# First units of a state-space scan reordered: inputs at once, extremes ahead of the setup, C rows first, and products of zeros on TensorE

### What is the reference?

```python
# x: (32, 750, 64); three state-space layers, halved in time between them; then attention and experts (not touched)
def _ssm_layer(x, A_log, Dp, W_dbc, W_dt, b_dt):
    A = -jnp.exp(A_log)
    dbc = jnp.einsum('ble,ce->blc', x, W_dbc)
    delta, Bm, Cm = jnp.split(dbc, [DT_RANK, DT_RANK + N_STATE], axis=-1)
    delta = jax.nn.softplus(jnp.einsum('blr,er->ble', delta, W_dt) + b_dt)
    dA = jnp.exp(delta[..., None] * A)
    dBx = (delta * x)[..., None] * Bm[:, :, None, :]
    _, hs = jax.lax.associative_scan(combine, (dA, dBx), axis=1)
    y = jnp.einsum('blen,bln->ble', hs, Cm)
    return y + Dp * x
...
h = _L0_tok_ref(x, ...)
h = h + _L0_attn_ref(_layernorm(h), ...)
h = h + _L0_ffn_ref(_layernorm(h), ...)
```

### Which lines change?

The small parameter columns are loaded by a transfer of their own ahead of the others, and the four input parts of phase 0 are asked for at once. The delta rows of units 0 and 1 and the extremes of phase 0 are made ahead of the setup products, in another PSUM bank. Short products of zeros run on TensorE at places where it waits. In period -2 the mixed product of unit 0 is ahead of the picks and VectorE's product follows them; the C rows are picked, made and spread first, one slot per transfer with a semaphore of its own. The work of periods -1 and 0 is regrouped. A tensor `wZ` that nothing reads is no longer computed.

```diff
@@ transfers (SyncE, and ScalarE's queue) @@
-        first = [(packed[:, :], a["packed"]), (wtok[:, :, :], a["w_tok"]), (AT[:, :, :], a["alogT"])]
+        SMALL = slice(PACK_AT[4], PACK_AT[8])
+        first = [(packed[:, PACK_AT[8]:], a["packed"][:, PACK_AT[8]:]), (packed[:, 0:PACK_AT[4]], a["packed"][:, 0:PACK_AT[4]]),
+                 (wtok[:, :, :], a["w_tok"]), (AT[:, :, :], a["alogT"])]
...
+                def first_c_rows():
+                    w = unit(0)[2]
+                    for j, done in enumerate((c0_d, c_d[0])):
+                        for b in range(2):
+                            sp.dma_start(Ct[0][64 * b:64 * b + 64, j, 0:w],
+                                         rowsd[i, 2 * b + j:2 * b + j + 1, 0:w].to_broadcast([64, w])).then_inc(done, 16)
...
-            load(0)
-            sp.wait_ge(params_in, PARAMS)
-            for i in range(1, 4):
+            for i in range(4):
                 load(i)
...
+            act.dma_start(packed[:, SMALL], a["packed"][:, SMALL]).then_inc(small_in, 16)
             for dst, src in first:
                 act.dma_start(dst, src).then_inc(params_in, 16)
             act.preload_act_table_set("natural_log_exp_and_others")
+            rows_out(0)
+            rows_out(1)
             act.wait_ge(params_in, PARAMS)
@@ TensorE @@
+            def idle_products(count):
+
+                for _ in range(count):
+                    pe.matmul(bank[7][:, 0:128], wqkv[:, 0:128], wqkv[:, 128:256], start=True, stop=True)
...
                 if s is not None:
                     pe.wait_ge(rw_a, EVENT_AT[n + 1])
-                    extreme_rows(s).then_inc(dec_p, 1)
                     extremes_row(s)
                     extremes_spread(s)
+                    idle_products(5)
                     bounds_transposed(s)
+                    idle_products(2)
                     ranks(s)
+                    pe.wait_ge(setup_v, SETUP_V)
                     quadratic(s)
+                    mixed(0)
                     picks(s)
                     pe.wait_ge(dec_v, s * DECV + DECV)
-                if nxt:
+                    rows(made_in(-1)[0])
+                    weighted_b(0, 0)
+                    summed(0)
+                    weighted_b(0, 1)
+                    rows(made_in(0)[0])
+                if nxt and n >= 0:
                     weighted_b(n + 1, 0)
...
+            pe.wait_ge(zeroed, 1)
+            idle_products(9)
+            pe.wait_ge(w0_v, 1)
+            rows(0)
+            rows(1)
+            extreme_rows(0, bank[5], 0)
+            idle_products(4)
+            extreme_rows(0, bank[5], 1).then_inc(dec_p, 1)
             pe.wait_ge(params_in, PARAMS)
@@ ScalarE @@
                 if s is not None:
-                    softplus(n + 2, 0)
+                    softplus(0, 0)
                     bounds(s)
+                    act.wait_ge(setup_v, SETUP_V)
                     exponents(s)
-                    softplus(n + 2, 1)
+                    softplus(0, 1)
                     fast_weights(s)
-                    softplus(n + 2, 2)
+                    softplus(0, 2)
                     onehot_of(s)
+                    softplus(1, 0)
                     spread_weights(s)
                 if n == -1:
-                    decay(n + 1, 0)
+                    rows_out(made_in(-1)[0])
+                    decay(0, 0)
+                    softplus(1, 1)
+                    decay(0, 1)
+                    rows_out(made_in(0)[0])
+                    softplus(1, 2)
+                    return
@@ VectorE @@
+                if n == -1:
+                    load(0, 0)
+                    recur(0, 0)
+                    by_delta(0)
+                    output(0)
+                    load(0, 1)
+                    recur(0, 1)
+                    return
+                if n == 0:
+                    product(1)
+                    read(0, 0)
+                    read(0, 1)
+                    by_delta(1)
+                    extremes(p)
+                    output(1)
+                    extremes_of_row(p)
+                    return
...
                 if s is not None:
-                    extremes(s)
-                    extremes_of_row(s)
                     lowest(s)
                     smallest_delta(s)
                     classes(s)
                     ranked_and_quadratic(s)
+                    last_setup()
                     picks(s)
+                    product(0)
...
```

More of the change, by code:

```diff
@@ L32 @@
 QKVW = 216
-SETUP_V = 3
+SETUP_V = 4
 NE, HID = 16, 128
@@ L130, in program @@
         wCT = sb("wCT", [64, LAYERS, 128])
-        wZ = sb("wZ", [128, LAYERS, 128])
         w0pm = sb("w0pm", [128, LAYERS, 34])
@@ L213, in features_bank, with rows_bank @@
             return (bank[2], bank[3], attended(n), bank[4 if n % 2 else 5])[f]
+        def rows_bank(k):
+            return bank[1 if k == 1 else 0]
         def of_heads(t, at, count):
@@ L233, in program @@
         params_in = sem("params_in")
+        small_in = sem("small_in")
+        w0_v = sem("w0_v")
         later_in = sem("later_in")
@@ L249, in program @@
         c_d, s_d = ([sem(f"{k}_d{i}") for i in range(2)] for k in "cs")
+        c0_d, rs0_a = sem("c0_d"), sem("rs0_a")
         dec_v, dec_p, dec_a = sem("dec_v"), sem("dec_p"), sem("dec_a")
@@ L406, in landed @@
             def landed(k):
+                if EVENTS[k][0] == 0:
+                    sp.wait_ge(c0_d, 32)
                 for m, sems in zip(EVENTS[k], (c_d, s_d)):
@@ L444, in spread_rows @@
                 if c_of == 0:
-                    c_rows(c_of)
+                    first_c_rows()
                 if c_of is not None and c_of >= Z_OF:
@@ L538, in x_ready, with extreme_rows @@
                     pe.wait_ge(x_in[n - 3], 16)
-            def extreme_rows(p):
+            def extreme_rows(p, dst=bank[0], part=None):
                 l, c, U = PHASES[p]
                 w = WIDTH[l] // 2
-                for n in range(UB[p], UB[p + 1]):
+                turns = range(2 * U) if part is None else range(4 * part, 4 * part + 4)
+                for n in range(UB[p] + turns[0] // 2, UB[p] + turns[-1] // 2 + 1):
                     x_ready(n)
-                for i in range(2 * U):
+                for i in turns:
                     at = 2 - 2 * (i // 4)
-                    mm = pe.matmul(bank[0][32 * (i % 4):32 * (i % 4) + 32, 0:w], w0pm[:, l, at:at + 32],
+                    mm = pe.matmul(dst[32 * (i % 4):32 * (i % 4) + 32, 0:w], w0pm[:, l, at:at + 32],
                                    xcols(l, c + i * w, w), start=(i < 4), stop=(i >= 2 * U - 4))
@@ L554, in rows @@
                 c_of, s_of = EVENTS[k]
-                after(pe, rw_a, k)
+                if k > 1:
+                    after(pe, rw_a, k)
                 if c_of is not None and c_of >= Z_OF:
@@ L560, in rows @@
                     p, _, w, x = unit(c_of)
-                    pe.wait_ge(sel_a, p + 1)
+                    if c_of == 0:
+                        pe.wait_ge(rs0_a, 1)
+                    else:
+                        pe.wait_ge(sel_a, p + 1)
                     for c in range(2):
@@ L568, in rows @@
                     for c in range(2):
-                        mm = pe.matmul(bank[0][64 + 32 * c:96 + 32 * c, 0:w // 2], w0pm[:, l, 2:34],
+                        mm = pe.matmul(rows_bank(k)[64 + 32 * c:96 + 32 * c, 0:w // 2], w0pm[:, l, 2:34],
                                        x[:, w // 2 * c:w // 2 * c + w // 2], start=True, stop=True)
@@ L680, in period @@
                     extremes_spread(NP - 1)
-                if here and not new:
+                if n > 0 and not new:
                     weighted_b(n, 1)
@@ L690, in period @@
                     pe.wait_ge(dec_v, p * DECV + (3, 8)[q - 1])
-                for e in made_in(n)[:1 if k == 1 else None]:
-                    rows(e)
-                if nxt and (not new or q == 0) and k != 1:
+                if n > 0:
+                    for e in made_in(n)[:1 if k == 1 else None]:
+                        rows(e)
+                if nxt and (not new or q == 0) and k != 1 and n > -1:
                     summed(n + 1)
@@ L739, in period @@
                     extremes_row(NP - 1)
-                elif n + 2 < UNITS and k != 1:
+                elif n + 2 < UNITS and k != 1 and n > -2:
                     mixed(n + 2)
@@ L994, in _ @@
             mm.then_inc(setup_p, 1)
-            pe.wait_ge(setup_v, 2)
+            pe.wait_ge(setup_v, 1)
             for l in range(LAYERS):
@@ L998, in _ @@
             mm.then_inc(setup_p, 1)
-            pe.wait_ge(setup_v, SETUP_V)
             pe.wait_ge(zeroed, 2)
@@ L1086, in spread_weights, with rows_of_c @@
                 act.wait_ge(dec_v, p * DECV + DECV)
-                for j in range(STATIC):
[L1088 to L1092, removed]
+                def rows_of_c():
+                    for b in range(2):
+                        blk = slice(64 * b, 64 * b + 64)
```

(72 more changed lines are left out.)

### What did one profiled run look like?

One profiled execution on the slowest core, in us unless ns is written; L12 is line 12 of the kernel. 1 busy time (PEld: TensorE's weight loads), 2 busy tenths in 40 slices (PEclk: granted clock), 3 DMA queues, 4 the chain that ended last, 5 costly groups with the idle time before them and its releaser, 6 DMA issues.

```text
span 754.2 us, 11942 instructions
## 1 busy us (share of the span) xinstructions
PE 678.5 (90%) x3858; PEld 341.6 (45%) x3858; DVE 531.5 (70%) x844; ACT 434.7 (58%) x795; POOL 442.0 (59%) x410
## 2 busy tenths in 40 slices
PE   5689999998999998755998888979999999999997
PEld 2345444444545454323666666744343434444342
DVE  2399899998989999696458888447673645637271
ACT  1688777868878785742566666446362534435260
POOL 1388777787778777673666666336163544536150
PEclk9799999999999999795799999689999999999999
DMA  4356554455434643225000000099275272618100
GB/s 136 115 153 156 152 149 116 120 128 135 110 92 123 150 119 93 59 65 113 1 2 2 4 7 5 1 195 211 42 156 121 63 157 48 150 35 178 34 1 20
DMA packets 30061, 70.06 MB, mean 93 GB/s; under 512 B 4564, under 2 KB 20136, under 8 KB 29608
## 3 DMA queue, kind: packets, MB, share of 16 engines
q1 hardware_dynamic: 29688, 68.58, 38.5%
q10 hardware_dynamic: 304, 0.63, 0.2%
HBM read 66.77 MB, written 2.43 MB: 92 GB/s over the span
## 4 chain that ended last, share of the span: by engine, by line
PE 45%; DVE 5%; ACT 3%; DMA 1%; issue 1%; POOL 0%; SPq 0%; DVEq 0%; POOLq 0%; ACTq 0%
PE pair L882 22%; PE pair L968 11%; PE pair L796 3%; PE pair L845 2%; PE pair L811 2%; ACT big L1256 2%; PE pair L859 1%; PE pair L763 1%; DMA big<-dispatched 1%; PE pair L821 1%; PE pair L874 1%; PE pair L868 1%; DVE big L1644 0%; DVE big L1950 0%; DVE big L1618 0%
## 5 line engine op out<-in xcount | busy, mean ns | idle before, releaser
L1924 POOL TENSOR_TENSOR hidden<-xs,big 128x502 f32<-128x502 f32 (+1 forms) x96 | 111.8, 1165 | 140.4 <-PE pair L882 119.4
L1323 ACT ACTIVATE tmp<-pair 128x502 f32<-128x502 f32 (+1 forms) x192 | 102.5, 586 | 117.7 <-PE pair L882 117.7
L1950 POOL TENSOR_TENSOR big<-big 94x512 f32<-94x512 f32 (+3 forms) x120 | 89.1, 778 | 47.0 <-DVE big L1679 47.0
L1771 DVE TENSOR_TENSOR big<-pair,tmp 128x502 f32<-128x502 f32 (+1 forms) x144 | 91.2, 675 | 30.5 <-ACT tmp L1323 25.4
L1469 DVE TENSOR_TENSOR_SCAN pair<-tmp,pair 128x750 f32<-128x750 f32 (+1 forms) x56 | 95.9, 1712 | 7.8 <-ACT tmp L1057 7.6
L882 PE MATMUL pair<-hidden,w 64*128 64x502 f32 (+1 forms) x384 | 98.1, 588 | 2.1 <-POOL hidden L1924 2.1
L882 PE MATMUL pair<-xs,w 64*128 64x502 f32 (+1 forms) x384 | 99.1, 593 | 0.0
L1796 POOL TENSOR_TENSOR big<-big,work 128x750 f32<-128x750 f32 (+1 forms) x28 | 45.8, 1635 | 79.2 <-ACT big L1031 79.2
L524 PE MATMUL pair<-big,work 128*128 128x512 f32 x112 | 60.7, 623 | 3.2 <-DVE work L1481 3.1
L968 PE MATMUL pair<-big,w 128*64 128x502 f32 (+1 forms) x288 | 61.5, 584 | 0.0
L882 PEld LDWEIGHTS pair<-hidden,w 64*128 64x128 f32 x384 | 37.4, 189 | 46.5 <-issue 43.3
(11 more groups left out here) (202 smaller groups left out, 1316.2 us busy)
## 6 DMA issues: line engine op xcount, KB each, us to landing
big<-dispatched SPq DMA_DIRECT2D x40, 502.0 KB, 6.7
spread<-rowsd SPq DMA_DIRECT2D x48, 375.0 KB, 5.6
spread<-rowsd SPq DMA_DIRECT2D x48, 187.5 KB, 3.4
big<-in_x SPq DMA_DIRECT2D x12, 375.0 KB, 6.2
big<-dispatched SPq DMA_DIRECT2D x8, 498.0 KB, 5.9
spread<-rowsd SPq DMA_DIRECT2D x8, 374.0 KB, 5.2
w<-in_w SPq DMA_DIRECT2D x5, 512.0 KB, 7.1
big<-in_x SPq DMA_DIRECT2D x1, 1500.0 KB, 7.1
```

The costliest lines, as they stand in the source:

```text
L1323: act.activation(sT[i % 4][:, 0:w], bank[BANK1[i]][:, 0:w], ACT.Silu).then_inc(silu_a, 1)
L1771: v.tensor_tensor(hidT[i % FF][:, 0:hi - lo], bank[BANK2[i]][:, 0:hi - lo], sT[i % 4][:, 0:hi - lo], ALU.mult)\
L1924: pool.tensor_tensor(xw[e % 4][:, 0:hi - lo], xs[:, lo:hi], wx[:, e, 0:hi - lo], ALU.mult)\
L1950: ins = eng.tensor_tensor(dst.rearrange("p u (h f) -> p u h f", f=HF)[:, :, :, at:at + m], t[:, :, :, 0:m], t[:, :, :, k:D], ALU.mult)
```

### How fast was the old version?

| | before |
|---|---|
| median time of 3 runs (us) | 750.21 (749.59 to 751.65) |
| the profiled execution (us) | 756.12 |
| its span in the trace (us) | 754.2 |
| busy: TensorE, VectorE, ScalarE, GpSimd | 90%, 70%, 58%, 59% |
| mean granted TensorE clock | 0.956 |

### What did the forecast say?

Nothing is saturated in the first 47 us, a chain from engine to engine; later VectorE sets the pace. Savings of 3.5 + 1 + 3 = 7.5 us, all carried to the end, gave 742.7 us, range 739.5 to 746.5.

### Faster or slower?

Faster: a run takes 0.70% less time than it did.

The changed kernel takes 745.23 us (median of 5 runs, 741.38 to 746.98) against 750.21 before, a ratio of 0.9930 with an interval of 0.9907 to 0.9953: 5.0 us less. The profiled execution took 741.38 us with a span of 739.5. Measured again beside the experiments, the unedited kernel took 748.73 us against 750.74 before, 0.9951 (0.9910 to 0.9992). The ratios leave disturbed runs out, so they can differ from the quotient of the medians.

What follows compares the result with a forecast made beforehand.

Steps and rivals of the forecast that it cites:

- earlier inputs: Before the extremes: inputs in at 10.5 us, extremes from 18.83 to near 12.5, setup products taking part back; 3.5 us left.
- the clock: Classification, 18.83 to 29.09 us: zeros hold the high level, short products save about 1 us, mixed product takes some back.
- the order behind the picks: Picks to unit 1's load: mixed product ready, fewer stops between scans, C row in halves; 17.9 us becomes 14.9, saving 3.
- carried to the end: After unit 1's load: all 7.5 us reach the kernel's end, because VectorE sets the pace with little slack.
- The prediction's strongest way to be wrong: Parameters and first spread rows some 4 us later, bounds and picks held up; unit 1's load 2 us later, 752 us.

### Why was the prediction right in its time and wrong in its steps?

Predicted were 742.7 us (739.5 to 746.5) as a sum of 3.5 us by earlier inputs, 1 by the clock and 3 by the order behind the picks, all carried to the end. Measured were 745.23, 5.0 us less. The forecast of a faster kernel held. Of its steps the first had the inputs alone as its cause and half the size, the clock's gave nothing, the third was too large, and the lead was carried as far as the last scan. In what follows the extremes are VectorE's first reduction of the delta row over the inputs, and the load of unit 1 is its first operation for the scan of the second unit.

**The main cause is the setup's place, together with the inputs asked for at once.** The prediction said that the extremes of the inputs came late because three input parts were asked for late. In the trace before, TensorE's first delta row, at 11.82 us, waits for VectorE's last setup step. With the setup products alone put back ahead of the extremes in the changed kernel, the extremes go from 10.08 to 19.33 us, the load of unit 1 from 40.55 to 50.85, and no gain is left (1.0035 of the time before, 0.9984 to 1.0085). With the inputs alone asked for at once, the kernel before gets slower (752.68 us, 1.0038, 1.0014 to 1.0062): the parameters then come in at 8.5 in place of 6.5 us. The Trainium skill, "DMA: Bandwidth & Descriptors", section "Issuing engines are not separate DMA queues", says that transfers started by different engines run on the same 16 DMA engines and interleave; the 2 us agree. The inputs are needed all the same: in the changed kernel with them late the extremes come at 14.50, the load of unit 1 at 48.90, and the gain is gone as well (1.0038, 0.9982 to 1.0093). So of the 8.75 us at the extremes (18.83 to 10.08) some 4.3 are there with the late inputs already, and 4.4 come with the inputs at once, but only behind the new order; up to the load of unit 1, neither of the two gains anything without the other.

Seen along the path, 6.20 of the 8.75 us are the earlier start of the first delta row (5.62 against 11.82 us). The other 2.55 lie between it and the extremes, 4.46 us against 7.01: before, TensorE waits there twice for ScalarE's copies (0.64 and 0.58 us), and its products run at the low level. The second PSUM bank and the clock were not separated there, and the small transfer that brings the columns of w0 at 4.3 us was not tried alone.

**The size of this step** was 3.5 us at the row of the extremes: the extremes were to come near 12.5 us, and the setup products behind them to take part back. Measured are 7.28 (the second reduction of that row at 19.94 us before, at 12.66 after). The extremes came at 10.08, and the setup products, 1.5 us long, took back 1.47 of the 8.75 us.

**Part of it is given back in the classification**, which the prediction expected to become shorter: from that reduction to the picks it takes 11.50 us (12.66 to 24.16) against 8.79. ScalarE's and TensorE's timeline of the kernel after:

```profile
14.24 1.00 ACT L1060 ACTIVATE work<-spread,packed,wdtc 128x750 f32<-128x750 f32 x1
15.14 0.28 ACT L1102 ACTIVATE low<-low,packed 128x1 f32<-128x1 f32 x1
...
20.63 0.26 ACT L1122 ACTIVATE onehot<-onehot 64x64 f32<-64x64 f32 x1
```

```profile
20.10 2.08 PE L537 MATMUL pair<-big,quad 128*128 128x512 f32 x2 [0.50 <-DVE quad L1487]
21.97 1.00 PE L538 MATMUL pair<-big,quad 128*128 128x238 f32 x2
22.90 0.69 PE L655 MATMUL pair<-onehot,AT 64*128 64x64 f32 x2
```

The bounds, ready at 13.84 us, wait 1.3 us behind unit 0's softplus on ScalarE (0.6 before), and the picks, whose one-hot is ready at 20.89, wait 2.0 us behind the mixed product (0.14 before): 2.5 of the 2.7 us. The second is only an exchange: with the picks put ahead of the mixed product they came 1.74 us earlier, but TensorE's next products started at 25.11 us in both orders, and VectorE's first load came no earlier. The prediction's strongest way to be wrong was that parameters and spread rows come later, the softplus then holds up the bounds and the mixed product the picks, and the early gain is spent. Most of it happened: the parameters came later (9.1 against 6.5 us), and both stages were held up. But unit 0's spread rows came 6.2 us earlier, and the cost was 2.7 us and not the whole gain.

**The clock step failed.** The prediction read the granted clock of 0.72 in the first part of the classification as a mixture of levels, which it was, and expected 1 us if the products of zeros held the high level, 2.4 GHz. TensorE's timeline of the kernel before, a setup product of 128 columns and one of 128 columns in the classification, each recorded as two instructions:

```profile
6.94 0.63 PE L991 MATMUL pair<-packed,wtok 64*64 64x128 f32 x2
...
19.43 0.38 PE L606 MATMUL pair<-packed,smx 128*1 128x128 f32 x2 [0.75 <-DVE smx L1403]
```

Before, the setup products start 0.42 us apart: the low level, 1.2 GHz, although the clock's column reads 1.00 there, ahead of its first recorded change. The Trainium skill, "TensorE: Matmul & The Clock Gate", section "What's actually happening", says that the throttled state is the default, which activity releases; the slow start of the kernel before agrees. At 19.43 us that kernel is at the high level; it falls at 21.9 and is back at 32.2 us. After, the setup products start 0.22 us apart, at the high level, which falls at 13.4 us while products of zeros are running and is back at 23.6 us: the low stretch is as long as before, and more of the classification lies in it. Without the zeros the clock falls and rises at the same times, and unit 1 is loaded at 40.56 us against 40.55: they buy nothing.

**The order behind the picks** was to save 3 us and saved 1.9 in the first trace of the changed kernel: from the end of the picks' copy (24.52) to unit 1's load (40.55) are 16.03 us against 17.94. VectorE's waits in it are 2.08, 0.48 and 0.28 us, 2.84 in sum, against 2.96, 1.62 and 0.40 before, 4.98. The wait of 2 us for the first load was foreseen; the two for TensorE behind the extremes of the next phase were not. In a second trace of the same kernel, with TensorE at the low level for longer, the stretch is 19.66 us, longer than before. What this regrouping brings alone wasn't tried. In the first trace the steps make 7.28 - 2.71 + 1.91 = 6.48 us.

**Carried to the end** was sized without the clock behind it. In the first trace the lead of 6.48 us is 7.6 at the last scan, but the span is 14.7 us shorter. The other 7.1 can't be put down to the change: the unedited changed kernel, traced again, took 419.1 us behind the start of its last scan where the first trace took 410.1 and the kernel before 417.2, and the kernel before with only the inputs asked for at once took 409.8. The executions traced add to it: that before (756.12 us) lies above the timed runs of its kernel (749.59 to 751.65), and that after (741.38) is the fastest of its five. In the second trace TensorE stays at the low level until 31 us and is there again from 37.9 to 41.3 us, so that unit 1's load comes at 44.34 and the lead over the one trace of the kernel before is 2.7 us (4.5 at the last scan). So the lead itself is 2.7 to 6.5 us by where the clock stands, and the time 0.9930 or 0.9951 of that before. That the predicted range held is partly luck: a first step twice as large made up for a clock step that was nil and a classification that became longer, and measured again the same kernel took 748.73 us, which lies above the range.

### What carries over to other kernels?

Ask of a late first stage which semaphore its first instruction waits for: here it was another engine's setup, and the transfers, which looked late, gained nothing alone. Queue what needs only a small transfer ahead of what needs the large ones, then ask for its inputs early, both together. Judge a change of a few microseconds by marks in the trace, and take a second trace of the same kernel before believing the first.

### What did the runs show of the hardware that was not expected?

Products of zeros in the waits did not keep TensorE at the high level: the granted clock fell at 13.4 us while they ran, and in the same place without them. They did bring that level earlier: two products of 375 columns take 0.79 us at 7.36 us with the zeros, and 1.49 us at 7.20 us without them. But the first nine zeros also put off the first delta row from 4.73 to 5.62 us, and the extremes came only 0.22 us earlier (10.08 against 10.30). The same program rose again at 23.6 us in one execution and at 31 us in another; with a second stretch at 0.50 in the latter, from 37.9 to 41.3 us, this moved the load of unit 1 by 3.8 us. Where the experts start, some executions have a stretch at 0.50 and others none: from 490 to 515 us the granted clock is 0.86 in the kernel before and 1.00 in the first trace of the changed kernel, 0.80 in its second. Of the eight traces, the four with such a stretch there need 416.6 to 419.1 us behind the start of the last scan, the four without 409.8 to 411.1.
